# Attention with keys as rows: the spread of the reciprocals on ScalarE, later steps for what follows the maxima, both projections in one PSUM bank

**Profile.** The page is one execution under the profiler, slowest core; times in us unless marked ns, Lnnn a source line. Parts: engine busy times, 40 slices in busy tenths (PEclk is TensorE's granted clock), DMA queues, the critical chain, the costliest instruction groups (busy, mean ns, idle before and its releaser), DMA issues. The chain is left out here.

```text
span 1537.4 us, 29593 instructions
## 1 busy us (share of the span) xinstructions
PE 1337.0 (87%) x7992; PEld 1065.7 (69%) x7992; DVE 808.8 (53%) x2154; ACT 629.0 (41%) x1462; POOL 528.2 (34%) x596
## 2 busy tenths in 40 slices
PE   6999898999999999995667776777867799999998
PEld 4887666777777777773455555565654699999997
DVE  7979634333333333334644554555557476666666
ACT  2443633444444444441333433444434344444443
POOL 1004343333333333316766546546261111111110
PEclk8999999999999999997788888898888999999999
DMA  4024046775766576334421111111110000000000
GB/s 103 0 86 126 4 127 193 212 227 178 209 178 188 158 211 197 117 90 128 134 70 42 48 51 48 46 51 38 37 62 15 8 15 15 14 14 14 14 7 15
DMA packets 106195, 134.20 MB, mean 87 GB/s; under 512 B 30131, under 2 KB 90131, under 8 KB 106099
## 3 DMA queue, kind: packets, MB, share of 16 engines
q1 hardware_dynamic: 62627, 59.05, 13.2%
q0 software_dynamic: 15456, 48.62, 11.5%
q10 hardware_dynamic: 28016, 25.31, 4.9%
HBM read 100.66 MB, written 32.01 MB: 86 GB/s over the span
## 5 line engine op out<-in xcount | busy, mean ns | idle before, releaser
L786 POOL DMA_INDIRECT xg<-n_rows,idx x191 | 181.1, 948 | 300.8 <-DVE wS L2254 230.3
L1321 PE MATMUL ps<-wgu,xT 128*128 x764 | 259.2, 462 | 0.7 <-ACT xT L1107 0.7
L1321 PE MATMUL ps<-wdn,hT 88*128 (+1 forms) x892 | 228.3, 381 | 4.8 <-ACT hT L1143 2.4
L2428 DVE TENSOR_REDUCE nmx<-ps 128x1 f32<-128x333 f32 x256 | 125.6, 496 | 174.3 <-PE ps L1321 171.5
L1201 ACT ACTIVATE pT<-ps 128x512 f32<-128x512 f32 x192 | 114.5, 597 | 241.7 <-PE ps L1321 230.4
L815 POOL DMA_INDIRECT yg<-y_rows,slotG x128 | 123.5, 965 | 146.1 <-DVE nmx L2428 94.1
L1321 PEld LDWEIGHTS ps<-wdn,hT 88*128 88x128 f32 x892 | 154.1, 190 | 23.5 <-issue 4.9
L1321 PEld LDWEIGHTS ps<-wgu,xT 128*128 128x128 f32 x764 | 129.9, 190 | 42.4 <-issue 1.4
L2257 DVE TENSOR_TENSOR hC<-sg,ps 128x176 f32<-128x176 f32 x191 | 64.5, 338 | 170.8 <-ACT sg L1117 170.3
L2260 DVE COPY hT<-ps 88x256 f32<-88x256 f32 x191 | 80.3, 420 | 131.1 <-PE ps L1417 131.1
L1117 ACT ACTIVATE sg<-ps 128x176 f32<-128x176 f32 x191 | 60.7, 318 | 189.2 <-PE ps L1321 189.2
(11 more groups left out here) (325 smaller groups left out, 2974.0 us busy)
## 6 DMA issues: line engine op xcount, KB each, us to landing
y_rows<-yC ACTq DMA_DIRECT2D x191, 128.0 KB
wgu<-in_wgu SPq DMA_DIRECT2D x64, 352.0 KB
wdn<-in_wdn SPq DMA_DIRECT2D x64, 176.0 KB
xg<-n_rows,idx POOLq DMA_INDIRECT x191, 3.0
kraw<-in_kD SPq DMA_DIRECT2D x8, 308.0 KB, 2.9
x<-in_x SPq DMA_DIRECT2D x4, 512.0 KB, 4.9
n_rows<-nB SPq DMA_DIRECT2D x4, 512.0 KB, 4.4
yg<-y_rows,slotG POOLq DMA_INDIRECT x128, 2.8
```

What stands on the lines that cost most here:

```text
L786: pool.indirect_dma_start(out=xg[:, b % XS, :], out_offset=None, in_=n1_rows, in_offset=bass.IndirectOffsetOnAxis(ap=idx[:, b:b + 1], axis ...
L1321: return pe.matmul(o, lhsT, rhs, start=start, stop=stop, **kw)
L2428: dve.tensor_reduce(nmx[:, gi % 2, t, q:q + 1], ps[:, k % SCORE_BANKS, 0:NK1], AX, ALU.max, negate=True).then_inc(d_mx, 1)
```

**Starting point.**

- time, median of 3 runs: 1541.38 us (1541.26 to 1541.51)
- profiled execution: 1539.17 us, span 1537.4 us, mean granted TensorE clock 0.937
- busy share of the span: PE 87%, PEld 69%, DVE 53%, ACT 41%, POOL 34%
- the second attention's 256 maxima: from 741.5 to 1196.8 us of the span
- in the 460 us from 800 to 1260 us: busy PE 349.18, DVE 244.51, ACT 192.96, POOL 200.41 us

**Task.**

```python
def _L1_xattn_ref(x, context, w_qkv, w_proj, b_proj):
    NUM_HEADS = 16                       # D = 16
    qkv = (x @ w_qkv.T).reshape(B, N, 3, H, D).transpose(2, 0, 3, 1, 4)
    q, k, v = (qkv[0], qkv[1], qkv[2])
    kv = context.reshape(B, N_c, 2, H, D).transpose(2, 0, 3, 1, 4)
    k = jnp.concatenate([kv[0], k], axis=2)      # 77 + 256 keys
    v = jnp.concatenate([kv[1], v], axis=2)
    attn = jnp.einsum('bhnd,bhmd->bhnm', q * scale, k)
    attn = jax.nn.softmax(attn, axis=-1)
    out = jnp.einsum('bhnm,bhmd->bhnd', attn, v)
    return out.transpose(0, 2, 1, 3).reshape(B, N, C) @ w_proj.T + b_proj

x = x + jnp.tanh(g_ffn[0]) * _L0_ffn_ref(_layernorm(x), ...)          # 64 experts, 8 chosen
x = x + jnp.tanh(g_xattn[1]) * _L1_xattn_ref(_layernorm(x), ctx_2048, ...)
x = x + jnp.tanh(g_ffn[1]) * _L1_ffn_ref(_layernorm(x), ...)          # 8 low-rank experts, 2 chosen
```

**Modification.** The spread of the reciprocals goes from GpSimd to ScalarE, as a function of its own in ScalarE's list. The transposed maxima, the six banks, the values and all that follows stand one or two steps later, which lengthens the last batch's tail by two steps. Both tiles' projections go into the two halves of bank 3, one after the other, and the residuals wait for both; the router's transposes use the same two halves. The units for the next batch stand at other steps, and the values' unit changes its place in their order.

```diff
-        U_K, U_Q, U_V = 1, 2, 5
-        ROWS_OF = {3: (0, 0), 4: (1, 0), 6: (0, 2), 7: (1, 2), 8: (0, 4), 9: (0, 6), 10: (1, 4), 11: (1, 6)}
-        UNIT_AT = ((11,), (13, 14), (16, 17), (19,), (21,), (23, 24), (26,), (28,), (33,), (35,), (37,), (40,))
+        U_K, U_Q, U_V = 1, 2, 6
+        ROWS_OF = {3: (0, 0), 4: (1, 0), 5: (0, 2), 7: (1, 2), 8: (0, 4), 9: (0, 6), 10: (1, 4), 11: (1, 6)}
+        UNIT_AT = ((12,), (14, 15), (18, 19), (22,), (24,), (26,), (28, 29), (33,), (35,), (37,), (39,), (43,))
...
-        TURN_AT, LAND_AT, MOVE_AT = 6, 7, 8
-        BANK_AT = (10, 11, 12, 14, 15, 16)
-        VALUES_AT, AWAY_AT, DEN_AT, SPREAD_AT, RETURN_AT, ATT_AT = 18, 19, 21, 22, 24, 25
+        TURN_AT, LAND_AT, MOVE_AT = 7, 8, 9
+        BANK_AT = (12, 13, 14, 16, 17, 18)
+        VALUES_AT, AWAY_AT, DEN_AT, SPREAD_AT, RETURN_AT, ATT_AT = 20, 21, 23, 24, 26, 27
...
-        PROJ_AT, RES_AT = ((18, 19), (20, 21)), (20, 22)
-        E_VE_AT, E_POW_AT, E_RSTD_AT, E_NORM_AT = 22, 24, 25, (26, 26)
-        E_TURN_AT, E_COPY_AT, E_LOGITS_AT, E_TAKE_AT = (27, 29), (28, 30), 31, 31
+        PROJ_AT, RES_AT = (20, 21), (22, 23)
+        E_VE_AT, E_POW_AT, E_RSTD_AT, E_NORM_AT = 23, 24, 26, (26, 27)
+        E_TURN_AT, E_COPY_AT, E_LOGITS_AT, E_TAKE_AT = 28, (29, 29), 30, 31
...
-        SELECT_AT = tuple(range(10, 21))
-        HEAD_HIGH_AT, HEAD_HALF_AT, HEAD_TURN_AT, HEAD_RANKS_AT, HEAD_LOW_AT, HEAD_COPY_AT = 13, 25, 27, 29, 31, 33
+        SELECT_AT = tuple(range(14, 25))
+        HEAD_HIGH_AT, HEAD_HALF_AT, HEAD_TURN_AT, HEAD_RANKS_AT, HEAD_LOW_AT, HEAD_COPY_AT = 14, 28, 30, 32, 34, 36
...
-            def spread_rec(b, gi):
-
-                pool.wait_ge(d_den, second_of(group(b, gi) + 1))
-                after(pool, d_rx, second_of(group(b, gi)))
-                pool.sem_inc(pool_turn, 1)
-                pool.tensor_copy(recX[:], rec[:].unsqueeze(3).broadcast_to([P, TB, HPV, P // HPV])).then_inc(d_rx, 1)
...
+            def d_spread(b, gi):
+
+                act.wait_ge(d_den, second_of(group(b, gi) + 1))
+                after(act, d_rx, second_of(group(b, gi)))
+                act.copy(recX[:], rec[:].unsqueeze(3).broadcast_to([P, TB, HPV, P // HPV])).then_inc(d_rx, 1)
...
                 if n := group_at(b, k, AWAY_AT):
                     d_away(*n)
+                if n := group_at(b, k, SPREAD_AT):
+                    d_spread(*n)
...
-            def d_project(b, t, part):
-                if part == 0:
-                    pe.wait_ge(d_att, ATT_STEPS * NG1 * (b + 1))
-                    after(pe, d_x, TB * b + t)
-                for g in range(part * NG1 // 2, (part + 1) * NG1 // 2):
-                    last = mm(ps[:, 3, D:2 * D], attN[:, g, t * P:(t + 1) * P], wproj[:, g, :], g == 0, g == NG1 - 1)
-                if part:
-                    last.then_inc(d_pr, 1)
...
+            def d_project(b, t):
+
+                pe.wait_ge(d_att, ATT_STEPS * NG1 * (b + 1))
+                after(pe, d_x, TB * b)
+                for g in range(NG1):
+                    last = mm(ps[:, 3, t * D:(t + 1) * D], attN[:, g, t * P:(t + 1) * P], wproj[:, g, :], g == 0, g == NG1 - 1, skip_group_check=True)
+                last.then_inc(d_pr, 1)
...
-            d_project(BATCH - 1, 0, 0)
-            d_project(BATCH - 1, 0, 1)
             pe.wait_ge(f_low, LOW_CHOSEN)
             pe.wait_ge(d_den, second_of(GROUPS * BATCH))
             first_base(2)
-            d_project(BATCH - 1, 1, 0)
-            d_project(BATCH - 1, 1, 1)
+            for t in range(TB):
+                d_project(BATCH - 1, t)
...
             def d_residual(b, r):
                 t = TB * b + r
                 own.at(total[0] + t)
-                dve.wait_ge(d_pr, t + 1)
+                dve.wait_ge(d_pr, TB * (b + 1))
                 dve.wait_ge(d_bias, t + 1)
-                dve.scalar_tensor_tensor(out=x[:, bass.ds(t, 1), :], in0=ps[:, 3, None, D:2 * D], scalar=tg[:, 1:2],
+                dve.scalar_tensor_tensor(out=x[:, bass.ds(t, 1), :], in0=ps[:, 3, None, r * D:(r + 1) * D], scalar=tg[:, 1:2],
```

More of the change, by code:

```diff
@@ L498, in e_turned @@
         def e_turned(b, r):
-            return E_STEPS * b + (6 if last_batch(b) else 5 + 2 * r)
+            return E_STEPS * b + 6
         def e_copied(b, r):
-            return E_STEPS * b + (7 + r if last_batch(b) else 6 + 2 * r)
+            return E_STEPS * b + 7 + r
         LATE_TURN_AT, LATE_LOGITS_AT, LATE_EXP_AT = 1, 2, 5
@@ L951, in pool_batch @@
                         context(b + 1, 1 - s)
-                    if n_at := group_at(b, at, SPREAD_AT):
-                        spread_rec(*n_at)
                     if (n + 1) % 4 == 0:
@@ L995, in _ @@
                 pool_batch(b, b % 2, b // 2)
-            for gi in range(2, GROUPS):
-                spread_rec(BATCH - 1, gi)
             e_power(BATCH - 1)
@@ L1705, in d_dens @@
                 else:
-                    pe.wait_ge(d_mx, STEPS * b + TB * HPV * gi + DEN_AT + AHEAD - 1)
+                    before = TB * HPV * gi + DEN_AT + AHEAD - 1
+                    pe.wait_ge(d_mx, STEPS * b + (min(before, STEPS) if last_batch(b) else before))
                 ones_at = ident[:].rearrange("p (q e d) -> p q e d", q=HPV, e=2)
@@ L1721, in d_return, with e_turn @@
                 last.then_inc(d_rx, 1)
-            def d_project(b, t, part):
-                if part == 0:
-                    pe.wait_ge(d_att, ATT_STEPS * NG1 * (b + 1))
-                    after(pe, d_x, TB * b + t)
-                for g in range(part * NG1 // 2, (part + 1) * NG1 // 2):
-                    last = mm(ps[:, 3, D:2 * D], attN[:, g, t * P:(t + 1) * P], wproj[:, g, :], g == 0, g == NG1 - 1)
-                if part:
-                    last.then_inc(d_pr, 1)
-            def e_turn(b, r):
-                pe.wait_ge(e_in, E_STEPS * b + E_NORMED[1] if r == 0 else e_copied(b, 0))
+            def d_project(b, t):
[4 more added lines that the diff above has]
+                last.then_inc(d_pr, 1)
+            def e_turn(b):
+                pe.wait_ge(e_in, E_STEPS * b + E_NORMED[1])
                 pe.wait_ge(d_x, TB * (b + 1))
                 pe.wait_ge(d_att, att_read(b + 1, 0))
-                for c in range(DC):
-                    last = pe.transpose(ps[:, 3, D + c * P:D + (c + 1) * P], nS[:, r, c * P:(c + 1) * P], ident[:])
-                last.then_inc(e_in, 1)
+                for r in range(TB):
+                    for c in range(DC):
+                        last = pe.transpose(ps[:, 3, r * D + c * P:r * D + (c + 1) * P], nS[:, r, c * P:(c + 1) * P], ident[:])
+                    last.then_inc(e_in, 1)
             def e_logits(b, bank, at):
@@ L1804, in d_step @@
                 for t in range(TB):
-                    if k in PROJ_AT[t] and not (isinstance(b, int) and b == 0):
-                        d_project(b - 1, t, PROJ_AT[t].index(k))
+                    if k == PROJ_AT[t] and not (isinstance(b, int) and b == 0):
+                        d_project(b - 1, t)
                 for u, j, part, parts in units_at(b, k):
@@ L1809, in d_step @@
                 if not (isinstance(b, int) and b == 0):
-                    if k in E_TURN_AT:
-                        e_turn(b - 1, E_TURN_AT.index(k))
+                    if k == E_TURN_AT:
+                        e_turn(b - 1)
                     if k == E_LOGITS_AT:
@@ L2490, in e_step @@
                     if k == E_COPY_AT[r]:
-                        e_copy(b, r, 3, D)
+                        e_copy(b, r, 3, r * D)
                 if k == E_TAKE_AT:
@@ L2595, in _ @@
                 d_step(BATCH - 1, k)
+                if k == HEAD_LOW_AT:
+                    f_low_in(0, 0, HEAD_BANK)
             for t in range(TB):
```

**Forecast.** The prediction took TensorE to lead in the second attention's eight batches. Spread 36, maxima 7, residual 5 and clock 9, less 4 for the tail, gave 53 us, so 1488 us, range 1460 to 1520 us.

**Effect.** Faster: a run takes 4.5% less time than it did.

The changed kernel takes 1471.43 us in the median against 1541.32 us; the ratio is 0.9553 (95% interval 0.9493 to 0.9613), so it is 4.5% or about 70 us faster. One of its four runs, slow at a granted clock of 0.639, took 1935.99 us; it counts in this median but not in the ratio, and the other three took 1466.78 to 1474.36 us. Its profiled execution, the fastest of the four, took 1466.78 us with a span of 1465.0 us and a mean granted clock of 0.958.

A forecast was written before the change was run, and what follows sets the result against it.

The forecast's parts named there:

- TensorE leads in this stretch, and its waits lie on the path: Second attention's eight batches: ScalarE's exponentials and VectorE's maxima mostly wait for TensorE, so its 46.4 us wait delays the end.
- The spread is late because it stands in GpSimd's queue: Second attention: GpSimd runs in order, the spread behind gathers and row sums; TensorE waits 46.4 us in 10 waits.
- Of the spread's 46 us, 36 come back, and some more by the clock: TensorE's return transpose: moving the spread to ScalarE returns 36 of 46.4 us, since other waits move up.
- The maxima's extra step gives 7 us: Second attention: one more step between the maxima's move and use returns 7 of TensorE's 11.3 us wait for their transfer.
- Joint projections give 5 us: Second attention: removing the residual between the two projections returns 5 of TensorE's 8.0 us wait before the second.
- The clock gives 9 us: Second attention: fewer holes in TensorE's work raise its granted clock, worth 9 us, an estimate.
- The tail costs 4 us: Last batch's end: two more steps, and both projections behind the last base product, cost about 4 us.
- The slow side, that ScalarE would stand at the spread for the reciprocals: Second attention: ScalarE's wait delays exponentials and TensorE some 1.7 us in each of 32 groups; 1551 us; slower: chance 0.08.

**Why the prediction was right in its direction and range, and wrong in its terms.**

The kernel became 4.5% faster (1541.32 to 1471.43 us, ratio 0.9553, interval 0.9493 to 0.9613). Forecast were 1488 us and a range of 1460 to 1520 us, so the time lies in the range and the way was right. The main cause of the gain is another one than forecast: **the later steps, which give the maxima's way from VectorE over TensorE, ScalarE and DMA back to TensorE more room, bring about 3%; the spread on ScalarE brings about 1.5%.** With all of the change but the spread's move the kernel took 1490.30 us (ratio 0.9706); with the spread's move alone 1512.51 us (0.9857). These ratios are against the kernel before as it was measured beside each run, at 1536 to 1537 us. The two gains nearly add up: 2.9% and 1.4% against 4.5%. That it is the later steps within the rest: with the later steps, the joint projections and the units merely shifted along in their old order, the spread on GpSimd, the kernel took 1495.08 us (0.9710), and with the joint projections alone 1539.82 us (1.0017). Later steps without the joint projections were not run.

- *TensorE leads in this stretch, and its waits lie on the path.* Right. TensorE's idle time between the first and the last maximum fell from 125.9 to 77.1 us, and the stretch shrank by 73.6 us.
- *The spread is late because it stands in GpSimd's queue.* Right, as far as it was tested. GpSimd's copy takes 400 ns and ScalarE's 395 ns, so speed is not the cause. With only the context's work moved from step 10 to step 16 and the spread left on GpSimd, TensorE's wait for it fell from 46.4 to 29.2 us and the time by about 25 us. The forecast named gathers and row sums ahead of the spread; at the place read in the trace, 3.6 us of the context's work stood there too.
- *Of the spread's 46 us, 36 come back, and some more by the clock.* This step failed. With the spread alone moved, the wait for it fell from 47.3 to 3.8 us, but the kernel gained only 24 us, with all that the clock gave, and TensorE's idle time in the stretch of the maxima fell by only 19.9 us: 22.5 us came back as longer waits at the transfer of the maxima (15.2 to 24.7 us), at the low part of the keys (13.0 to 21.7 us) and at `qP` (11.1 to 15.4 us). TensorE runs one list in order, and the removed wait had hidden that the next ones were late too.
- *The maxima's extra step gives 7 us.* This term was mis-sized most. With the maxima's transposes, copy and transfer one step later, so that two steps and not three lie between the transfer and its first use, the changed kernel took 1493.29 us: that step alone is worth about 23 us (12 to 34 by the two intervals), with a wait of 20.1 us that comes back. The forecast took the 11.3 us of that wait in the trace before as its upper bound. But a wait shown in a trace is what is left after the longer waits ahead of it: once TensorE no longer stood for the spread, this one was 24.7 us. The wait for the split of the maxima, 12.5 us before and 0.8 us after, had no term in the forecast at all.
- *Joint projections give 5 us.* Not seen: alone they gave nothing (ratio 1.0017, interval 0.9995 to 1.0039). The 8.0 us of waits for the residual went, and the wait for the split of the maxima grew from 12.5 to 19.7 us. What they give together with the later steps was not run apart.
- *The clock gives 9 us.* Too small. TensorE was busy 24.9 us less in the stretch, for 2124 matmuls and not 2137, at a granted clock of 0.89 instead of 0.84. By the clock alone 329.65 us of busy time would become 311 us (times 0.84/0.89), about 18 us less, an estimate; what the rest is was not taken apart. After one of the long waits before, a group of four matmuls took 1.76 us where a like one ahead of the wait had taken 1.03 us, and the granted clock around them was 0.63 and 1.00: TensorE came out of the wait mostly at the lower of its two levels (1.2 and 2.4 GHz). The Trainium skill, "TensorE: Matmul & The Clock Gate", section "Part 1: The HAM clock gate", says that "the default state is throttled, and activity releases the throttle"; this trace agrees, with 1.76 against 1.03 us. The 30 us that the forecast took as free of such holes, at a clock of 0.96, were not free of waits: TensorE stood 7.5 us in them, at most 1.8 us at a time; in the 20 us at a clock of 0.70 it stood 6.6 us, 3.8 us of that at once.
- *The tail costs 4 us.* Not shown. What follows the last maximum became 3.5 us longer (340.1 to 343.6 us). But with a kernel whose tail is not longer (the context's work moved alone) it was 342.4 us, and with the longer tail (all but the spread's move) 340.5 us, so that 3.5 us lie within what differs between executions.
- *The slow side, that ScalarE would stand at the spread for the reciprocals.* It did not come about: ScalarE waited for them twice in the changed kernel, for 1.4 us in all, and its exponentials still wait for TensorE.

So it was partly luck that the time lies in the range: the errors offset each other, too much for the spread and the joint projections, too little for the transfer's step and the clock, and the gain of about 70 us was still a third more than the 53 us forecast.

What stays open: of the later steps' 3%, the transfer's step is shown as about half. How the other half divides between the split of the maxima (a wait of 12.5 us before, 0.8 after), the steps behind the values and the other work that stands later was not run apart. With the spread on GpSimd the wait for it also was shorter, 26.7 us with the units' new order and 36.3 us with the old one.

Why two steps were short for the transfer can be read in one place of the kernel with the spread alone moved: 2.5 us passed from the start of issuing the two transfers to the first matmul that used them, and TensorE, there after 1.5 us, stood for the last 1.02 us of that. The Trainium skill, "DMA: Bandwidth & Descriptors", section "Anatomy of one DMA", gives a fixed cost of about 2.0 us for one DMA, on the path by GpSimd, however small it is; the 2.5 us here are for two transfers of 4 KB by another path, issued one after the other by ScalarE in 0.6 us each, and from the start of the second issue 1.9 us passed, so they are of the same order.

**What to carry to other kernels.**

In a list of steps that an engine runs in order, a wait in the trace is no bound for what its removal, or that of the wait ahead of it, is worth: take the longest away, and the next ones grow. So look at the chain as a whole, and give each hand-over between engines, a small DMA above all, a distance in steps that fits its duration at the pace of the kernel *after* the change, when steps are shorter (here 1.8 us in the mean before and 1.5 us after, by the stretch of the maxima over its 256 steps). And where a short operation comes late, look first at what stands ahead of it in its engine's list; moving that may do as much as moving the operation (here about 25 us against 24 us).

**What was not expected of the hardware.**

A hole of some us can cost twice. In the kernel before, a wait of 3.80 us for the spread was followed by matmuls mostly at the lower clock level (a granted clock of 0.63 where it had been 1.00 ahead of the wait, and 1.76 us for what took 1.03 us). Over the stretch of the maxima a third of the 73.6 us gained (24.9 us) came as shorter busy time and not as less waiting, about 18 us of it by the clock, by the estimate from the two granted clocks.
